# Attention of a vision tower put into one global order, with row maxima and denominators moved by transfers, the diagonal masked by Pool, and idle products in two early stretches

## The chip, the cores and the metric

The kernel runs on one core of a Trainium2 chip. The metric is the device time of one execution in microseconds, the median of several runs. Five engines work side by side and wait for each other on semaphores: TensorE (PE, with its weight loads shown as PEld), VectorE (DVE), ScalarE (ACT), GpSimd (POOL) and SyncE (SP), which here only issues transfers. Each engine takes its instructions strictly in the order in which the program lists them.

## The reference, cut to what matters

```python
h = tokens(x)                              # 4 x 1024 tokens of 64 channels
h = h + mixer(layernorm(h))
h = h + block(layernorm(h))

def block(x):                              # per batch: 4 heads, 2 key heads of 16 channels
    q, k, v = rope(rms(x) @ wq.T), rope(rms(x) @ wk.T), rms(x) @ wv.T
    scores = where(causal, q @ k.T / 4, -1e30)
    x = x + softmax(scores) @ v @ wo.T
    flat = rms(x)
    weights = top2(softmax(flat @ router_w.T))         # over 8 experts
    out = sum(weights[:, e] * ((silu(flat @ w1[e].T) * (flat @ w3[e].T)) @ w2[e].T) for e in range(8))
    return x + out
```

## The kernel before

Four batches of 1024 tokens are handled as two pairs (p), with 64 channels of either batch on 64 partitions each. Stages follow each other: tokens and mixer, norms, rotation of queries and keys, projection of the values (`values()`, L1107 on), attention, experts.

**Operands of attention.** Queries and keys are split in a high and a low part and stacked on 64 rows per key head in `QT` and `KT`, so that one product gives an exact score. SP does the stacking by 72 transfers, 12 of queries and 6 of keys for each batch, in the order of the batches (`stack_queries` L331, `stack_keys` L361), and then issues the loads of the experts' weights (L382 to L384).

**Row maxima.** The 40 "units" of a batch (`max_units`) are products of 128 queries with up to 512 keys; DVE reduces each to a column of row maxima (`find_max`, L878). The products wait for a free bank of a ring of four. When the units of a half (512 queries) are done, `split_max` (L884 to L895) writes the negated maxima in two parts, a "turn" (L1168) transposes them in eight small products, and `place_max` (L655) puts them into rows 32 to 35 and 96 to 99 of `QT` by four ACT instructions.

**Probabilities.** For each half and block j of 128 keys there are two "probability units" (L1213), one for each query head of a key head. Each makes two products in two banks, with a mask product ahead (L1208) where the block lies on the diagonal; ACT applies the exponential to each bank (L669). There are 12 blocks for each batch, 4 in half 0 and 8 in half 1, so 24 probability units for each batch and 96 in all. A value group (L1225) multiplies a block's four heads with the values; a column of ones in the values gives the denominators. `output_half` (L647) takes the result out.

**Denominators.** A product with `den_sel` (L1035) spreads a half's denominators, ACT takes logarithm and exponential (L618, L623), and DVE multiplies (L903).

**The order.** Batches follow each other, half 0 ahead of half 1. In PE's list the units of the next batch lie between the probability units of this one (`slots_until`). The chain of pair 0 (projection `wo`, variance, routing) stands in the last batch, where there are no units left; the chain of pair 1 is spread over the experts' stage. SP sends the tokens of pair 0 to the experts (L390, L391), stores the routing weights (L395) and loads them spread over partitions (L406, the gates) as soon as the chain has them.

Of the kernel before, what the change touches and what calls it, by code (L numbers as in the profile page):

```python
# [19 lines left out]
ALU = mybir.AluOpType  # L20
ACT = mybir.ActivationFunctionType
AX = mybir.AxisListType
F32 = mybir.dt.float32
# [31 lines left out]
          ("ident2", 64), ("expert_id", 8), ("eps5", 1), ("eps6", 1), ("eps56", 1), ("head_rows", 4)]  # L55
# [28 lines left out]
def ring_slots(units):  # L84

    first = sum(u[0] < 4 for u in units)
    slots, begin = [], []
    for b in range(BATCH):  # L90
        begin.append(len(slots))
        own = [("unit", b, i) for i in range(len(units))]
        own.insert(first + 2, ("turn", b, 0))
        if b >= 2:
            own.insert(9, ("den", b - 2, 1))
            own.insert(5, ("den", b - 2, 0))
        slots += own + [("turn", b, 1)]
    return slots, begin + [len(slots)], first
# [7 lines left out]
def vit_tower(nc, x, tok_W, params_d, dft_d, rope_d, masks_d, w1_d, w3_d, w2_d, out):  # L106
# [3 lines left out]
    slots, begin, FIRST = ring_slots(units)  # L110
    ready_at = slots.index(("turn", 0, 0)) + 1
    UNITS = 2 * PAIRS

    with ExitStack() as ctx:
# [14 lines left out]
        masks = sb("masks", [P, 6, P], BF16)  # L129
# [5 lines left out]
        khigh = sb("khigh", [P, TOK], F32R)  # L135
        klow = sb("klow", [P, TOK], F32R)
# [3 lines left out]
        negmax = sb("negmax", [P, 2, 4, P], F32R)  # L140
        w_dram = nc.dram_tensor("routing_weights", [EXPERTS, BATCH * TOK], F32, kind="Internal").ap()

# [51 lines left out]
        w_high, w_low = kt_flat[:, 0:NW], kt_flat[:, NW:2 * NW]  # L194
# [31 lines left out]
        keys_in = [sem(f"keys_in{b}") for b in range(BATCH)]; queries_in = [sem(f"queries_in{b}") for b in range(BATCH)]; maxima_placed = sem("maxima_placed")  # L226
# [3 lines left out]
        den_ready = sem("den_ready"); den_log = sem("den_log"); rden_ready = sem("rden_ready"); attn_ready = sem("attn_ready")  # L230
# [23 lines left out]
        NB = 2 * NG  # L254
        NHALF = NB // 3
        UNITS_BY, TURN_AT = 5, 6
        AHEAD = 31

        def slots_until(b, k):


            if k < NHALF:
                start = ready_at if b == 0 else begin[b] + ahead(b)
                if k < TURN_AT:
                    left = begin[b + 1] - 1 - start
                    return start + min(left, -(-left * (k + 1) // UNITS_BY))
                return begin[b + 1]
            if b == BATCH - 1:
                return begin[BATCH]
            return begin[b + 1] + -(-ahead(b + 1) * (k + 1 - NHALF) // (NB - NHALF))  # L270

        def ahead(b):
            return AHEAD + (2 if b >= 2 else 0)

        def logit_bank(m):
            return 4 + m % 3

        def slot_bank(*slot):
            return (0, 1, 2, 7)[slots.index(slot) % 4]
# [3 lines left out]
        for i, slot in enumerate(slots):  # L283
            if slot[0] != "unit" and i >= ready_at:
                n = next(n for n in range(BATCH * NB) if slots_until(*divmod(n, NB)) > i)
                ring_after.setdefault(n, []).append(slot)

        side_attn = [("wo", 0, 0, 7), ("wo", 0, 1, 8), ("var", 0, 0, 10), ("var", 0, 1, 11), ("den", 2, 0, 12),  # L290
                     ("route", 0, 0, 13), ("pick", 0, 0, 14), ("den", 2, 1, 15), ("pick", 0, 1, 15), ("pick", 0, 2, 16),
                     ("pick", 0, 3, 17), ("pick", 0, 4, 18), ("den", 3, 0, 19), ("turn", 0, 0, 20)]
# [5 lines left out]
        for i, beat in enumerate(side_attn):  # L298
            attn_at.setdefault((BATCH - 1, beat[3]), []).append(i)
# [1189 lines left out]
```

## Time and profile before

| | us |
|---|---|
| median of 3 runs | 519.32 (518.74 to 520.34) |
| profiled execution, its own time | 520.91 |
| its span, first to last instruction | 519.0 |
| PE busy | 426.2 (82%) |
| DVE busy | 276.8 (53%) |
| ACT busy | 244.1 (47%) |
| POOL busy | 87.0 (17%) |
| mean granted clock of PE | 0.906 |

Attention's first unit starts at 146.3 us, its first probability unit at 159.6, and its last value group ends at 336.4; the experts' stage fills the rest. Of the profiled time, 1.9 us lie outside the span. PEclk of 1.00 is 2.4 GHz and 0.50 is 1.2 GHz. Ends of PE's products are modelled, so a stream of products is best read from start to start.

### The profile page before, as it was taken

The page shows a single profiled execution, that of the slowest core. Times are in us where ns is not written, and L with a number is a line of the kernel's source. Part 1 is how long each engine was busy: PE and PEld are TensorE (multiplying, and loading weights), DVE is VectorE, ACT ScalarE, POOL GpSimd, SP SyncE. Part 2 cuts the span into 40 slices and gives each one's busy share as a digit, 9 for nine tenths or more (in the row PEclk, how much of TensorE's full clock was granted, in tenths as well). Part 3 has the DMA queues.
Part 4 walks back from the last instruction along what each step waited for, and adds up shares of the span by engine and source line. Part 5 has one row for each costly group of instructions (what it writes and reads, how often), then busy time and mean ns, then how long its engine had stood idle before and what let it go on. Part 6 is the DMA issues. An engine that isn't in the chain of part 4 may idle for free.

```text
span 519.0 us, 7683 instructions
## 1 busy us (share of the span) xinstructions
PE 426.2 (82%) x2974; PEld 218.3 (42%) x2974; DVE 276.8 (53%) x474; ACT 244.1 (47%) x455; POOL 87.0 (17%) x64
## 2 busy tenths in 40 slices
PE   2999867547997798888897868888888999999995
PEld 2665321122684454443443423333443444454452
DVE  0014636736765557557547834446675555555552
ACT  0026526057204367696677538774632343333331
POOL 9500000002400000000000214002420321221222
PEclk9999958679855879999979969999998999999998
DMA  8840002000456630000000001676080603300000
GB/s 306 354 164 1 0 0 71 11 1 0 81 96 102 103 85 2 2 1 1 1 1 0 3 1 32 134 172 155 9 165 4 174 11 98 76 4 9 11 0 21
DMA packets 13041, 31.98 MB, mean 62 GB/s; under 512 B 7229, under 2 KB 7485, under 8 KB 12493
## 3 DMA queue, kind: packets, MB, share of 16 engines
q1 hardware_dynamic: 8636, 29.52, 22.6%
q10 hardware_dynamic: 4368, 1.97, 1.4%
q8 instruction: 24, 0.39, 0.3%
q14 instruction: 13, 0.10, 0.1%
HBM read 21.39 MB, written 1.18 MB: 43 GB/s over the span
## 4 chain that ended last, share of the span: by engine, by line
PE 62%; DVE 15%; ACT 15%; issue 5%; DMA 1%; POOL 1%; POOLq 0%; DVEq 0%; SPq 0%; ACTq 0%
PE ps L1308 12%; PE ps L1338 10%; PE ps L1035 9%; PE ps L1225 6%; PE ps L1213 5%; PE ps L1029 5%; PE ps L1187 4%; ACT QT L655 3%; DVE work L998 3%; DVE small L878 3%; ACT early L669 3%; PE ps L1208 2%; PE ps L1168 2%; PE ps L1116 2%; PE ps L1350 2%
## 5 line engine op out<-in xcount | busy, mean ns | idle before, releaser
L878 DVE TENSOR_REDUCE small<-ps 128x1 f32<-128x512 f32 (+3 forms) x160 | 92.1, 631 | 57.6 <-PE ps L1187 56.6
L669 ACT ACTIVATE early<-ps 128x512 f32<-128x512 f32 (+3 forms) x192 | 83.2, 490 | 47.0 <-PE ps L1213 45.7
L704 ACT ACTIVATE early<-ps 128x512 f32<-128x512 f32 x96 | 56.4, 598 | 98.0 <-PE ps L1308 92.5
L1308 PE MATMUL ps<-QT,KT 64*128 64x512 f32 x576 | 85.6, 416 | 13.0 <-DVE work L998 7.4
L998 DVE TENSOR_TENSOR work<-early,ps 128x512 f32<-128x512 f32 x96 | 65.7, 687 | 47.2 <-PE ps L1308 24.9
L1035 PE MATMUL ps<-work,params 128*128 128x512 f32 (+2 forms) x120 | 62.3, 714 | 22.5 <-DVE work L775 12.2
L1308 PEld LDWEIGHTS ps<-QT,KT 64*128 64x128 f32 x576 | 51.5, 186 | 53.6 <-ACT early L704 26.8
L1338 PE MATMUL ps<-work,early 128*64 128x512 f32 x256 | 62.7, 611 | 0.8 <-DVE work L998 0.8
L1213 PE MATMUL ps<-QT,KT 64*128 64x512 f32 (+3 forms) x192 | 52.0, 449 | 7.4 <-ACT QT L655 6.0
L478 POOL TENSOR_TENSOR work<-work 128x512 f32<-128x512 f32 x24 | 30.8, 1282 | 144.6 <-DVE work L986 144.6
L1187 PE MATMUL ps<-KT,QT 64*128 64x512 f32 (+3 forms) x192 | 52.5, 453 | 0.3 <-DVE small L878 0.3
L1225 PE MATMUL ps<-early 128*32 128x512 f32 (+3 forms) x384 | 43.1, 523 | 0.9 <-ACT work L647 0.8
L1035 PEld LDWEIGHTS ps<-work,params 128*128 128x128 f32 (+2 forms) x120 | 19.2, 200 | 54.1 <-issue 25.0
L986 DVE TENSOR_TENSOR work<-ps,early 128x512 f32<-128x512 f32 x32 | 22.1, 691 | 32.0 <-PE ps L1338 32.0
L1208 PE MATMUL ps<-masks 64*128 64x128 bf16 x256 | 26.0, 229 | 12.7 <-ACT early L669 9.3
L1213 PEld LDWEIGHTS ps<-QT,KT 64*128 64x128 f32 x192 | 25.0, 201 | 25.3 <-ACT early L669 13.0
L1029 PE MATMUL ps<-early,spec 64*64 64x256 f32 x512 | 31.5, 403 | 0.8 <-DVE spec L729 0.8
L1187 PEld LDWEIGHTS ps<-KT,QT 64*128 64x128 f32 x192 | 30.3, 227 | 3.9 <-DVE small L878 3.1
L655 ACT ACTIVATE QT<-ps,params 4x512 fp32r<-4x512 f32 x32 | 21.8, 680 | 20.4 <-PE ps L1168 19.8
L1338 PEld LDWEIGHTS ps<-work,early 128*64 128x64 f32 x256 | 15.7, 138 | 31.7 <-issue 21.3
L1208 PEld LDWEIGHTS ps<-masks 64*128 64x128 bf16 x256 | 10.4, 96 | 41.3 <-ACT early L669 27.7
L461 POOL CAST KT<-work 128x1536 fp32r<-128x1536 f32 x1 | 1.5, 1464 | 156.1 <-PE ps L1187 156.1
(132 smaller groups left out, 414.6 us busy)
## 6 DMA issues: line engine op xcount, KB each, us to landing
early<-routing_weights SPq DMA_DIRECT2D x32, 256.0 KB, 6.1
early<-in_x SPq DMA_DIRECT2D x2, 2304.0 KB, 17.7
early<-in_x SPq DMA_DIRECT2D x2, 2048.0 KB, 12.6
QT<-high SPq DMA_DIRECT2D x32, 64.0 KB, 2.4
QT<-high SPq DMA_DIRECT2D x8, 256.0 KB, 4.7
QT<-low SPq DMA_DIRECT2D x8, 256.0 KB, 5.1
work<-in_rope SPq DMA_DIRECT2D x2, 512.0 KB, 4.8
QT<-low SPq DMA_DIRECT2D x16, 64.0 KB, 2.5
```

Of the source, the lines that this page charges most:

```text
L669: act.activation(PT[:, G % 4, 2 * g + a, 0:w], ps[:, logit_bank(2 * n + g), 0:w], ACT.Exp, scale=float(HD) ** -0.5).then_inc(probs_ready, 1)
L704: act.activation(silu1[:, n % 4, :], ps[:, n % 2, :], ACT.Silu).then_inc(silu_ready, 1)
L878: dve.tensor_reduce(dst, src, AX.X, ALU.max).then_inc(maxed, 1)
L998: dve.tensor_tensor(hid[:, n % 6, :], silu1[:, n % 4, :], ps[:, 2 + n % 2, :], ALU.mult).then_inc(hid_ready, 1)
L1029: mm = pe.matmul(ps[CHAN * q:CHAN * (q + 1), 2 * hf + half, 0:256], spec[rows, r, :], xb[rows, t:t + 3 * STRIDE + 1:STRIDE, :], start=r == ...
L1035: return pe.matmul(ps[rows, bank, :], lhsT, rhs, start=True, stop=True)
L1187: mm = pe.matmul(ps[:, bank, at:at + ns * P], QT[rows, b, h % 2, P * tb:P * (tb + 1)], KT[rows, b, P * s0:P * (s0 + ns)], start=not diag, ...
L1208: pe.matmul(ps[:, banks[g], 0:P], ident_of[rows_of(g), part, :], mask_st[rows_of(g), part, :], start=part == 0, stop=False, skip_group_che ...
L1213: pe.matmul(ps[:, banks[g], 0:t1 - t0], KT[rows_of(g), b, P * j:P * (j + 1)], QT[rows_of(g), b, a, t0:t1], start=not diag, stop=True, skip ...
L1225: mm = pe.matmul(ps[32 * h:32 * h + 32, 3, t0 - HALF * half:HALF], V[:, b, j, h // 2, :], PT[:, G % 4, h, 0:t1 - t0], start=(j == 0), stop ...
L1308: return pe.matmul(ps[:, bank, :], w[rows, q, i, :], cut(t[k // 2], k % 2)[rows], start=term == 0, stop=term == 2)
L1338: mm = pe.matmul(ps[rows, 4 + m % 2, :], w2[:, m % EPAIRS, i + odd, :], hid[:, (3 * m + i) % 6, :], start=i == odd, stop=i == odd + 1)
```

## The change

Eight halves are handled in one order over all batches, (batch, half): (0,0) (1,0) (0,1) (1,1) (2,1) (3,1) (2,0) (3,0), numbered k = 0 to 7. Units, probability units and value groups stand in a written list, `ORDER`: s is a slot (a unit, a turn or a step of the chain of pair 0), p a probability unit, v a value group. The first 24 units (half 0 of batches 0 and 1) and turn 0 come ahead of the first probability unit. A turn stands six units behind its half's last unit. The ring of slots has three banks; probability units have two pairs of banks.

A turn now gives eight rows. ACT copies them to `placing` in one instruction, and SP sends them into `QT` by four transfers of two rows each. These calls stand in SP's list behind the stacking of all four batches and the loads of the experts' weights. The denominators are spread by four transfers for each half, and Pool does the multiplication. Mask products of probability units go; Pool sets the entries over the diagonal to zero behind the exponential (`affine_select`), and the value group waits for it. One exponential covers both banks of a probability unit. The split of the experts' weights moves to probability unit 52 on Pool, its parts of pair 0's tokens to unit 75. In SP's list the transfers of pair 0's tokens come behind the last half's denominators. `keep_clock()` is a bf16 product of 512 columns into a bank nobody reads: one behind every other value product, and one behind each slot ahead of the first probability unit.

```diff
+HALVES = [(0, 0), (1, 0), (0, 1), (1, 1), (2, 1), (3, 1), (2, 0), (3, 0)]
+TURN_LAG = 6
+SPLIT_AT = 52
+DEN_LAG = 9
+CHAIN_AT = {('wo', 0, 0): 34, ('wo', 0, 1): 62, ('var', 0, 0): 66, ('var', 0, 1): 67, ('route', 0, 0): 74, ('back', 0, 0): 86}
+ORDER = ("25s 2p 3s 2p s p s p 2s 2s p s v 2s v s p s p s v s p 2s v p s p 2s p 2s p s v p 2s v 2s v 16s 2p s v 2s p 2s p "
...
             sp.dma_start(w2.rearrange("p q s o -> p (q s o)"), w2_d).then_inc(w2_in, 16)
+            def maxima_to_queries(k):
+                b, half = HALVES[k]
+                sp.wait_ge(max_staged, k + 1)
+                for h in range(HEADS):
+                    r = CHAN * (h // 2) + 32
+                    sp.dma_start(cut(QT[r:r + 2, b, h % 2, :], half).bitcast(F32),
+                                 placing[2 * h:2 * h + 2, k % 2, :].bitcast(F32)).then_inc(max_placed[k % 2], 16)
+            def denominators(k):
+                b, half = HALVES[k]
+                sp.wait_ge(o_out, k + 1)
...
+                for h in range(HEADS):
+                    sp.dma_start(cut(rden, k % 2)[32 * h:32 * h + HD],
+                                 cut(attn_o[b], half)[32 * h + HD:32 * h + 2 * HD]).then_inc(den_in[k % 2], 16)
+            moves = [(-1, maxima_to_queries, 0)]
...
+            for n, move, k in sorted(moves, key=lambda m: m[0]):
+                move(k)
+            denominators(LATE)
             for p in range(PAIRS):
                 sp.wait_ge(split3, 2 * (p + 1))
...
+            def over_denominators(k):
...
+                pool.tensor_tensor(o, o, cut(rden, k % 2), ALU.mult).then_inc(attn_ready, 1)
+            def mask_probs(G):
+                pool.wait_ge(probs_ready, 2 * G + 2)
+                at = PT[:, G % 4, :, 0:P]
+                pool.affine_select(at, at, [[0, HEADS], [1, P]], ALU.is_ge, 0.0, base=0, channel_multiplier=-1).then_inc(masked, 1)
...
+            def place_max(k):
+                act.wait_ge(max_turned, k + 1)
...
+                act.activation(placing[:, k % 2, :], ps[0:2 * HEADS, slot_bank("turn", k, 0), :], ACT.Copy).then_inc(max_staged, 1)
...
+                act.wait_ge(logits_t, n + 1)
+                act.activation(PT[:, G % 4, a::2, 0:w], ps[:, bank:bank + 2, 0:w], ACT.Exp,
                                scale=float(HD) ** -0.5).then_inc(probs_ready, 1)
...
+            def keep_clock():
+                pe.matmul(ps[:, 5, :], masks[0:CHAN, 0, :], masks[0:CHAN].rearrange("p m s -> p (m s)"), start=True, stop=True)
...
                 if a == 0 and j == 0:
-                    pe.wait_ge(maxima_placed, 8 * b + 4 * half + 4)
+                    pe.wait_ge(max_placed[k % 2], 16 * HEADS * (k // 2 + 1))
...
-                for part in range(2 if diag else 0):
-                    for g in range(KV):
...
+                pe.wait_ge(probs_ready, 2 * G + 2)
+                if P * j >= HALF * half:
+                    pe.wait_ge(masked, sum(P * groups[q][1] >= HALF * groups[q][0] for _, q in steps[:G + 1]))
```

## Rows read from the trace of the kernel before

**Rows 1.** Busy time by stage: length, PE, PEld, DVE, ACT, POOL, PEclk, DMA share, GB/s.

```profile
221.20:247.30 26.10, 22.87 (x204) 10.98 (x204) 18.27 (x34) 20.41 (x43) 0.00 (x0) 1.00 0.00 1
...
260.00:288.80 28.80, 25.78 (x204) 12.36 (x204) 18.45 (x34) 20.49 (x43) 0.00 (x0) 0.88 0.01 1
288.80:305.70 16.90, 10.32 (x116) 6.38 (x112) 10.28 (x16) 8.79 (x19) 4.91 (x2) 0.80 0.01 2
```

**Rows 2.** Costliest groups of the page: busy us, mean ns, idle before and releaser.

```profile
L878 DVE TENSOR_REDUCE small<-ps 128x1 f32<-128x512 f32 (+3 forms) x160 | 92.1, 631 | 57.6 <-PE ps L1187 56.6
L669 ACT ACTIVATE early<-ps 128x512 f32<-128x512 f32 (+3 forms) x192 | 83.2, 490 | 47.0 <-PE ps L1213 45.7
...
L478 POOL TENSOR_TENSOR work<-work 128x512 f32<-128x512 f32 x24 | 30.8, 1282 | 144.6 <-DVE work L986 144.6
...
L461 POOL CAST KT<-work 128x1536 fp32r<-128x1536 f32 x1 | 1.5, 1464 | 156.1 <-PE ps L1187 156.1
```

**Rows 3.** Timeline of SP's issues, 125 to 185 us: start, us, line.

```profile
154.74 0.59 SPq L366 DMA_DIRECT2D KT<-khigh  x1
...
180.71 0.58 SPq L384 DMA_DIRECT2D early<-in_w  x1
```

**Rows 4.** Transfers issued from 179 to 187 us: KB each, median us to landing.

```profile
early<-in_w SPq DMA_DIRECT2D x1, 512.0 KB, 5.7
KT<-khigh SPq DMA_DIRECT2D x1, 64.0 KB, 2.4
```

**Rows 5.** Timeline, 126 to 170 us: values, first maxima placed, sixteen maxima.

```profile
136.34 10.31 PE L1116 MATMUL ps<-params,work 64*128 64x32 f32 x61 [1.14 <-DVE work L847]
...
156.69 2.80 ACT L655 ACTIVATE QT<-ps,params 4x512 fp32r<-4x512 f32 x4 [8.43 <-PE ps L1168]
...
161.00 9.13 DVE L878 TENSOR_REDUCE small<-ps 128x1 f32<-128x512 f32 x16 [5.34 <-PE ps L1187]
```

**Rows 6.** Timeline of PE at full clock, 208 to 214 us.

```profile
208.51 0.28 PE L1208 MATMUL ps<-masks 64*128 64x128 bf16 x4
...
208.61 0.47 PE L1213 MATMUL ps<-QT,KT 64*128 64x512 f32 x2
...
208.92 0.40 PE L1182 MATMUL ps<-masks 64*128 64x256 bf16 x4
...
212.50 0.28 PE L1182 MATMUL ps<-masks 64*128 64x128 bf16 x3
...
213.15 1.07 PE L1225 MATMUL ps<-early 128*32 128x512 f32 x8
```

**Rows 7.** Chain of waits: one fp32 product of 512 columns (a denominator's), in two passes.

```profile
228.47 1.05 PE ps L1035 x2
```

**Rows 8.** Timeline of PE: turn and first scores of batch 2's half 1.

```profile
256.03 1.13 PE L1168 MATMUL ps<-params,negmax 128*128 128x128 f32 x8 [0.52 <-DVE negmax L895]
...
260.04 0.80 PE L1213 MATMUL ps<-QT,KT 64*128 64x512 f32 x2 [1.99 <-ACT QT L655]
```

**Rows 9.** Timeline: DVE's split of maxima beside Pool's split of weights.

```profile
297.09 3.45 POOL L463 TENSOR_TENSOR KT<-work,KT 128x1536 fp32r<-128x1536 f32 x1
297.30 3.36 DVE L895 SCALAR_TENSOR_TENSOR negmax<-small,negmax 128x8 fp32r<-128x8 f32 x2
```

**Rows 10.** Timeline of the end of attention and the experts' start.

```profile
321.23 0.51 SPq L390 DMA_DIRECT2D QT<-high  x1
...
323.10 1.31 SPq L391 DMA_DIRECT2D QT<-low  x1
...
336.30 1.66 PE L1308 MATMUL ps<-QT,KT 64*128 64x512 f32 x9
...
339.71 10.09 SPq L406 DMA_DIRECT2D early<-routing_weights  x16
...
348.55 0.68 DVE L986 TENSOR_TENSOR work<-ps,early 128x512 f32<-128x512 f32 x1
```

**Rows 11.** Transfers issued from 320 to 330 us: KB each, median us to landing.

```profile
QT<-low SPq DMA_DIRECT2D x4, 256.0 KB, 5.0
```

More of the change, by code:

```diff
@@ L81, in max_units @@
     return units
[L84 to L98, printed above, removed]
+HALVES = [(0, 0), (1, 0), (0, 1), (1, 1), (2, 1), (3, 1), (2, 0), (3, 0)]
@@ L109, in vit_tower @@
     NU, NG = len(units), len(groups)
-    slots, begin, FIRST = ring_slots(units)
-    ready_at = slots.index(("turn", 0, 0)) + 1
+    slots, pe_work, slots_until, steps, dens_at = ring_plan(units, groups)
+    unit_order = [slot[1:] for slot in slots if slot[0] == "unit"]
+    maxed_by = {k: max(i for i, (b, u) in enumerate(unit_order) if (b, units[u][0] // 4) == half) + 1
+                for k, half in enumerate(HALVES)}
+    first_unit = {min(i for i, (b, u) in enumerate(unit_order) if (b, units[u][0] // 4) == half): k
+                  for k, half in enumerate(HALVES)}
+    NSTEP = len(slots_until)
     UNITS = 2 * PAIRS
@@ L272, in ahead @@
[L272 to L276, printed above, removed]
         def slot_bank(*slot):
-            return (0, 1, 2, 7)[slots.index(slot) % 4]
+            return slots.index(slot) % 3
         ring_after = {}
         for i, slot in enumerate(slots):
-            if slot[0] != "unit" and i >= ready_at:
-                n = next(n for n in range(BATCH * NB) if slots_until(*divmod(n, NB)) > i)
+            if slot[0] != "unit":
+                n = next(n for n in range(NSTEP) if slots_until[n] > i)
@@ L315, in vit_tower @@
                 continue
[L316 removed]
+            bank = 7 if name == "back" else 6 + c
             side_before.append(last_on.get(bank))
@@ L883, in split_max @@
                 if half:
                     settle(dve.tensor_tensor(maxima[:, 1], maxima[:, 1], maxima_far, ALU.max))
-                if b:
-                    dve.wait_ge(max_turned, 2 * b - 1 + half)
-                parts = negmax[:, half].rearrange("p j (g m) -> p j g m", g=KV)[:, :, :, 32:36].rearrange(
-                    "p j g (a part) -> p part g a j", part=2)
-                most = maxima[:, half].rearrange("p (g a) j -> p g a j", g=KV)
-                if not b and not half:
-                    dve.wait_ge(pads_blank, 8)
@@ L1171, in max_slot @@
                     return
-                if i == 0:
+                if kind != "unit":
+                    chain(kind, b, i, bank)
+                    return
+                if unit_order.index((b, i)) in first_unit:
                     pe.wait_ge(keys_in[b], 16 * 3 * KV)
```

515 lines of the change are left out of this document (276 added, 239 removed), and 3 rows, old and new, of the table ORDER.

## Prediction

> **What bounds the kernel now.** I first read the table by stage. From 221.2 to 247.3, a half of sixteen probability units with the next batch's units between them, PE is busy 22.9 us of 26.1, DVE 18.3 and ACT 20.4: PE sets the pace. The same counts (x204) took 28.8 us from 260.0 on, at a granted clock of 0.88 [rows 1]. The costliest groups come next: the maxima are 92.1 us of DVE, the exponentials 83.2 us of ACT [rows 2], both under the 190 us of attention. Then the timeline where PE is idle: at each half the next scores wait for a turn (1.13 us) and four placements on ACT; of the 2.8 us of these [rows 5], 2.0 leave PE idle [rows 8]. The worst is 288.8 to 305.7, where PE is busy 10.3 us of 16.9 [rows 1]. Last I read SP's issues, since the change gives SP new work: it is issuing without a pause from 131.5 to 181.3, and again at the end of attention [rows 3, 10].
>
> **The first probability unit.** Maxima now reach `QT` by SP. `maxima_to_queries(0)` stands behind 72 stacking transfers and three loads, the last of which is issued at 180.71 and takes 0.58 us [rows 3]; nothing there waits for attention, so this time stays. Four issues at some 0.62 us each: the last starts at 183.2, and a small transfer lands 2.4 us after its issue [rows 4], at 185.6. The load ahead on the same queue takes 5.7 us to land [rows 4], so until 186.4; if the small ones are held behind it, 187. The bounds are 185.6 and 188; I take 187, because those transfers follow the largest one in the same queue. The Trainium skill (DMA: Bandwidth & Descriptors, Queues, rings and completion order) says that descriptors of one ring are consumed in their order; by it the landing is 187, by the 2.4 us alone 185.6, and no row here shows two such transfers apart. Before, the first unit ran right behind the placements, which end at 159.5 [rows 5]. Batch 1's keys are issued until 155.3 [rows 3], so the 24 early units (some 7 us a dozen, as sixteen wide ones took 9.1 [rows 5]) and turn 0 are done by about 170 even if the values take longer. That slack of 15 us hides the idle products: 16 in `values`, beside 10.3 us [rows 5], and 25 in the slots. Each is at least 0.21 us (512 columns at 2.4 GHz) and at most the 0.43 of half clock, so at most 18 us, mostly under DVE's maxima. They gain nothing either, as PE then stands idle up to 187.
>
> **From there to probability unit 16.** P0 to P7 are bound by ACT. A bank's exponential costs about 0.6 us at 512 columns; the mean of 0.49 over all widths [rows 2] makes a double one about 0.9, between 0.8 and 1.0. After unit 5 comes turn 1: 1.13 us [rows 8], one ACT copy (0.68, as one placement now [rows 5]), then 3 x 0.62 + 2.4 = 4.3: 6.1 us. P8 starts at about 187 + 11.5. From slot 36 to turn 2 at slot 60 are 24 steps, nearly all DVE's: 9.13 / 16 = 0.57 us each [rows 5], 0.6 with the gaps, so 14.4 us. Turn 2 takes 6.1 again, with six units (3.7 us) to cover it, and the split ahead of it 0.7. P16 starts at 187 + 11.5 + 14.4 + 6.9 = 219.8; with another 0.7 for turns and bank changes 220.5 (range 215 to 224). Before, at 221.2, 80 units, 32 probability units and 15 value groups were done; now 64, 16 and 7.
>
> **From P16 to the last value group.** Prices at full clock, start to start [rows 6]: a pair of products 0.31 (208.61 to 208.92); the masks ahead 0.10 (208.51 to 208.61); two masked units 0.65; so a unit 0.32 masked and 0.16 not, 0.26 on average as 24 of 40 are masked; a value group of 512 columns 1.0, narrower ones 0.78, 0.57 and 0.36 in proportion. A wide fp32 product is 1.05 [rows 7], a turn 1.13 [rows 8]. Tested on 221.2 to 247.3: 32 units 8.3, 16 pairs 5.1, masks 0.8, values 6.7, two denominators 2.1, turn 1.1: 24.1, of 26.1; the rest is the stop for placements in its middle.
> Now by sixteen probability units each (pairs 5.1): P16 to P31: 26 units 6.8, values 6.1, turn 1.1: 19.1. P32 to P47: 30 units 7.8, values 7.3, a projection 1.05, turn: 22.4. P48 to P63: 24 units 6.2, values 6.1, projection, turn: 19.6. P64 to P79: 16 units 4.2, values 5.9, two variances 2.1, routing 2.3 (sixteen small products, as two turns), two turns 2.3: 21.9. P80 to P95: narrow pairs 4.0, values 7.1, one transposition 0.3: 11.4. Sum 94.4. ACT (some 15 us a stretch) and DVE (30 units 18 us, chain 3) stay under it.
> To add: turns 3, 4 and 5 have 4 to 5 us of work to cover 6.1, together 4.7; half clock after two long stops, 28.8 - 26.1 = 2.7 each [rows 1], less where DVE is the bound, so 4.5; the last exponential, Pool's mask and the last value group 2.5. Pool's mask (four heads of 128 columns) is not in the trace: its nearest rows are a cast of 1536 columns in 1.46, so 0.5 for a third, and a two-operand step of 512 in 1.28 [rows 2]. I take 1.0, nearer to the latter; three blocks in buffers hide it except at the very end. Attention ends at 220.5 + 94.4 + 4.7 + 4.5 + 2.5 = 326.6 instead of 336.3. Pool's other moves, the eight multiplications and the token parts, have no one waiting close behind.
>
> **The start of the experts.** Before, the tokens went out at 321.2, under attention, and the experts' first product ran right behind it [rows 10]. Now SP has `denominators(7)` ahead of them, which wait for the last result: ACT copy 0.7, four issues 2.5, then the four transfers of batch 0, whose last starts 1.9 us after the first [rows 10] and lands 5.0 later [rows 11]: 10.1, so 336.7. Work that hid them is gone. Behind them SP issues batch 1's tokens, the weights' stores (8 x 0.62) and the gates; first gates come about 24 us after attention's end, 14 after the experts start, where DVE used the first at 348.55, 12.2 after [rows 10]: up to 1.9 us. PE also starts cold: 0 to 2.7. The last denominator's product leaves PE, -1.05. I take +2.5 for the three.
>
> **Sum.** 519.0 + (336.7 - 336.3) + 2.5 = 521.9 span, 523.8 with the 1.9 around it; the profiled execution lay 1.6 over the median, so a median of 522.2.
>
> **Rivals.** *A denser body.* Stops behind turns cost nothing, the clock stays up and DVE runs its 0.57 in the first stretch: -4.7 - 4.5 - 2 - 1 = 12 us less, 510. For it: no probability unit waits for ACT's placements. Against: each turn needs three engines and a transfer.
> *The start is not bound by SP.* If maxima 0 landed when they are ready, at 170, 17 us go: 505. Against: the place in SP's list.
> *Pool's masks bind.* They do from the point where one takes more than a block of the last eight gets, 11.4 / 8 = 1.4 us. At 2.6 each, eight blocks give 9.6 more: 532. Against: both neighbouring rows lie under 1.4 for their widths; for: none of them is this operation.
> *Pool holds DVE's splits.* Two steps of L895, 0.17 us each elsewhere, lasted 3.36 beside Pool's 3.45 [rows 9]. Pool now has 32 masks and more in attention; if each of seven splits is held by one Pool step of up to 1.3, 7 us: 529. The Trainium skill (SBUF — State Buffer, Who interferes with whom) says that a DVE instruction with two SBUF inputs contends with a Pool instruction that reads SBUF, and a reduction never does; by that rule, which the row bears out, the maxima stay free and only the splits are exposed.
>
> **How the numbers follow.** Forecast 0.50, its own range 514 to 529 (first stretch +-4, prices +-5%, experts' start +-2.5); denser body 0.27; start free 0.04; masks bind 0.12; splits held 0.07. Runs tell changes over 0.3% (517.8 to 520.9) from none. Faster: 0.27 + 0.04 + 0.07 of the forecast's low end, 0.38. Same: 0.13, all from the forecast. Slower: 0.30 + 0.12 + 0.07 = 0.49. The range takes in the denser body and the masks: 508 to 532.
>
> **What would show it.** First L1213-like product at 187, with PE idle from about 170 and SP's small transfers right behind the weights' loads. PE idle for 2 us or so ahead of units 8, 16 and 48; attention's end near 327; then 10 us of idle PE behind it while SP issues. A first probability unit before 180, tokens landing before attention ends, or masks over 1.4 us would prove me wrong.

## The result, and the profile after

The changed kernel took 533.08 us (median, 531.2 to 537.35), the kernel before 519.03 us beside it (516.53 to 520.34): a ratio of 1.029 (95% interval 1.021 to 1.037), so slower. The profiled execution took 531.79 us, its span 530.1, at a mean granted clock of 0.870. The forecast was 522.2 with a range of 508 to 532: the direction of the number was right, its size was not. In e3, e5, e7, e8, e13 and e15, below, one execution each ran in a slower state, which the medians include and the ratios leave out; without it e3's median is 503.70 us instead of 505.93, 29.4 us under the kernel after.

The timeline of SP's issues in the kernel after shows the queue that answers to [rows 3]:

```profile
129.03 1.25 SPq L350 DMA_DIRECT2D QT<-high  x2
...
172.02 3.68 SPq L380 DMA_DIRECT2D KT<-kparts  x6
175.75 0.60 SPq L396 DMA_DIRECT2D work<-in_w  x1
176.39 0.60 SPq L397 DMA_DIRECT2D work<-in_w  x1
177.04 0.59 SPq L398 DMA_DIRECT2D early<-in_w  x1
177.67 2.54 SPq L406 DMA_DIRECT2D QT<-placing  x4
...
329.58 8.21 SPq L418 DMA_DIRECT2D work<-work  x8
337.83 0.59 SPq L434 DMA_DIRECT2D QT<-high  x1
...
346.15 6.08 SPq L439 DMA_DIRECT2D routing_weights<-early  x8
353.46 10.68 SPq L450 DMA_DIRECT2D early<-routing_weights  x16
```

Attention's first maxima go out at 177.67, right behind the stacking and the weights. The tokens go out at 337.83, where [rows 10] have them at 321.23. PE's timeline shows what each costs:

```profile
160.78 0.48 PE L1294 MATMUL ps<-KT,QT 64*128 64x512 f32 x1
183.45 1.22 PE L1313 MATMUL ps<-QT,KT 64*128 64x512 f32 x4 [22.19 <-DMA QT<-placing]
...
315.19 0.85 PE L1329 MATMUL ps<-early 128*32 128x384 f32 x8 [1.54 <-POOL early L512]
...
320.36 0.30 PE L1350 MATMUL ps<-params,spec 128*128 128x128 f32 x1 [0.88 <-DVE spec L1042]
...
320.99 1.93 PE L1329 MATMUL ps<-early 128*32 128x512 f32 x8
...
327.70 0.44 PE L1313 MATMUL ps<-QT,KT 64*128 64x384 f32 x2 [0.63 <-ACT early L757]
...
332.22 2.46 PE L1329 MATMUL ps<-early 128*32 128x384 f32 x24
345.14 0.81 PE L1390 MATMUL ps<-QT,KT 64*128 64x512 f32 x2 [10.46 <-DMA QT<-low]
```

PE idles 22.2 us ahead of the first probability unit and 10.5 us ahead of the experts' first product (L1390). Between them its idle times are short, but the value group at 320.99 and the last ones, from 332.22, run slowly: at 320.99 eight products of 512 columns take 1.93 us, where [rows 6] have 1.07. The table by stage has the columns of [rows 1]; the stages are first unit to unit 8, first unit to unit 16, unit 64 to unit 81, and unit 81 to the last value group:

```profile
183.45:195.79 12.34, 12.11 (x50) 5.30 (x50) 5.85 (x9) 5.65 (x9) 2.55 (x4) 0.50 0.01 3
183.45:217.90 34.45, 31.91 (x172) 14.78 (x173) 24.46 (x43) 12.56 (x20) 5.10 (x8) 0.70 0.02 6
287.60:315.98 28.38, 24.88 (x187) 12.49 (x188) 19.77 (x38) 19.15 (x27) 8.43 (x9) 0.94 0.03 7
315.98:334.68 18.70, 15.06 (x115) 5.32 (x111) 3.89 (x11) 12.73 (x22) 6.64 (x10) 0.82 0.07 16
```

(The last two stages meet at unit 81. Unit 80's products start at about 313.2, right behind unit 79's, and PE then waits 1.54 us for the mask ahead of the value group at 315.19. All stages below have the same marks.)

And the page's costliest groups, in answer to [rows 2]:

```profile
L968 DVE TENSOR_REDUCE small<-ps 128x1 f32<-128x512 f32 (+3 forms) x160 | 92.8, 632 | 68.4 <-PE ps L1294 67.6
...
L757 ACT ACTIVATE early<-ps 128x1024 f32<-128x1024 f32 (+3 forms) x96 | 73.7, 809 | 66.8 <-PE ps L1313 66.2
...
L512 POOL TENSOR_SCALAR_AFFINE_SELECT early<-early 128x512 f32<-128x512 f32 x32 | 20.4, 641 | 141.2 <-ACT early L757 141.2
```

The maxima cost what they did. The exponentials, taken two banks at a time, cost 73.7 us of ACT instead of 83.2. A mask costs Pool 0.64 us.

The body of attention did get shorter. Before, 176.8 us lay between the first probability unit, right behind the placements at 159.5 [rows 5], and the experts at 336.30 [rows 10]; now 151.2 lie between the first unit and the last value group. Part of this is work moved ahead: 24 units stand before the first probability unit, where 12 stood. In sum, the first unit is 24.0 us later (183.45 against 159.5), attention 25.6 shorter, the experts wait 10.5 behind it, and their stage is 2.3 longer (185.0 against 182.7): 11.1 us more.

### The profile page after: what moved, and what is told of

It is laid out like the page before. It is cut to its first block, busy times and chain, and to the rows that moved or that the text cites. A ratio compares the mean times of both kernels' runs of the same rounds, so it can differ in the third digit from the quotient of the medians.

```text
span 530.1 us, 7267 instructions
## 1 busy us (share of the span) xinstructions
PE 424.0 (80%) x2743; PEld 213.4 (40%) x2743; DVE 273.5 (52%) x458; ACT 216.7 (41%) x335; POOL 117.3 (22%) x103
## 4 chain that ended last, share of the span: by engine, by line
PE 50%; DVE 12%; SPq 11%; ACT 10%; issue 9%; DMA 5%; POOL 2%; POOLq 0%; DVEq 0%; ACTq 0%
PE ps L1390 12%; PE ps L1420 10%; PE ps L1124 7%; SPq L350 5%; PE ps L1118 4%; PE ps L1329 4%; DVE work L1087 4%; PE ps L1294 3%; PE ps L1313 3%; SPq L380 3%; ACT early L757 2%; DMA QT<-placing 2%; PE ps L1432 2%; DVE small L968 2%; DMA work<-in_tok_W 1%
## 5 line engine op out<-in xcount | busy, mean ns | idle before, releaser
L968 DVE TENSOR_REDUCE small<-ps 128x1 f32<-128x512 f32 (+3 forms) x160 | 92.8, 632 | 68.4 <-PE ps L1294 67.6
L1390 PE MATMUL ps<-QT,KT 64*128 64x512 f32 x384 | 82.7, 442 | 23.2 <-DMA QT<-low 10.5
L757 ACT ACTIVATE early<-ps 128x1024 f32<-128x1024 f32 (+3 forms) x96 | 73.7, 809 | 66.8 <-PE ps L1313 66.2
L1313 PE MATMUL ps<-QT,KT 64*128 64x512 f32 (+3 forms) x192 | 48.3, 451 | 28.7 <-DMA QT<-placing 25.1
L1294 PE MATMUL ps<-KT,QT 64*128 64x512 f32 (+3 forms) x192 | 64.2, 448 | 4.1 <-DVE small L968 2.4
L1390 PEld LDWEIGHTS ps<-QT,KT 64*128 64x128 f32 x384 | 40.3, 193 | 62.0 <-issue 28.5
L1124 PE MATMUL ps<-work,params 128*128 128x512 f32 (+2 forms) x104 | 50.3, 687 | 16.2 <-DVE work L862 9.9
L512 POOL TENSOR_SCALAR_AFFINE_SELECT early<-early 128x512 f32<-128x512 f32 x32 | 20.4, 641 | 141.2 <-ACT early L757 141.2
L1329 PE MATMUL ps<-early 128*32 128x512 f32 (+3 forms) x384 | 46.0, 559 | 1.5 <-POOL early L512 1.5
L1313 PEld LDWEIGHTS ps<-QT,KT 64*128 64x128 f32 x192 | 23.9, 207 | 56.0 <-issue 29.2
L1390 PE MATMUL ps<-QT,kparts 64*128 64x512 f32 x192 | 41.3, 409 | 0.0
L1294 PEld LDWEIGHTS ps<-KT,QT 64*128 64x128 f32 x192 | 33.0, 213 | 17.1 <-DVE small L968 10.1
L1075 DVE TENSOR_TENSOR work<-ps,early 128x512 f32<-128x512 f32 x32 | 22.1, 691 | 30.4 <-PE ps L1420 29.5
L1124 PEld LDWEIGHTS ps<-work,params 128*128 128x128 f32 (+2 forms) x104 | 16.3, 193 | 45.6 <-issue 18.1
L1289 PE MATMUL ps<-masks 64*128 64x128 bf16 (+1 forms) x192 | 28.0, 249 | 2.9 <-DVE small L968 1.4
L1118 PEld LDWEIGHTS ps<-early,spec 64*64 64x64 f32 x512 | 19.2, 138 | 12.9 <-issue 4.4
```

The lines of the kernel that those rows point to most:

```text
L757: act.activation(PT[:, G % 4, a::2, 0:w], ps[:, bank:bank + 2, 0:w], ACT.Exp, scale=float(HD) ** -0.5).then_inc(probs_ready, 1)
L968: dve.tensor_reduce(dst, src, AX.X, ALU.max).then_inc(maxed, 1)
L1118: mm = pe.matmul(ps[CHAN * q:CHAN * (q + 1), 2 * hf + half, 0:256], spec[rows, r, :], xb[rows, t:t + 3 * STRIDE + 1:STRIDE, :], start=r == ...
L1124: return pe.matmul(ps[rows, bank, :], lhsT, rhs, start=True, stop=True)
L1294: mm = pe.matmul(ps[:, bank, at:at + ns * P], QT[rows, b, h % 2, P * tb:P * (tb + 1)], KT[rows, b, P * s0:P * (s0 + ns)], start=not diag, ...
L1313: mm = pe.matmul(ps[:, bank + g, 0:t1 - t0], KT[rows_of(g), b, P * j:P * (j + 1)], QT[rows_of(g), b, a, t0:t1], start=True, stop=True)
```

## The experiments

The theory behind the first four: SP's list, which now carries attention's small transfers behind others, sets both ends of attention, and these two ends are the whole loss; the rival: the body of attention is longer and the ends are hidden.

**e1, the start.** The first two maxima go ahead of most of the stacking; nothing else changes.

```diff
-            for b in (2, 3):
-                stack_queries(sp, b)
-                stack_keys(b)
+            maxima_to_queries(0)
+            stack_queries(sp, 2)
+            maxima_to_queries(1)
+            stack_keys(2)
+            stack_queries(sp, 3)
+            stack_keys(3)
```

> The changed kernel with one edit in SP's list: the copies of maxima 0 go out ahead of the stacking of batch 2, those of maxima 1 behind batch 2's queries; nothing else moves. Theory (SP's order holds the first probability unit): it runs at 163 to 166 us instead of 183.5, PE's long idle stretch goes, and the first section keeps its length of some 34 us, so the time falls by 16 to 20 us, to 513 to 517. Rival (the early part is bound by DVE's maxima and by the units' order, the wait for SP only covers it): the first unit moves but unit 16 hardly does, under 5 us gained.

Measured: 514.68 us, ratio to before 0.991 (0.989 to 0.992), 18.4 us under the kernel after. SP's issues in it:

```profile
149.79 2.49 SPq L380 DMA_DIRECT2D KT<-kparts  x4
161.80 2.46 SPq L389 DMA_DIRECT2D QT<-placing  x4
```

The first unit stands at 165.51 instead of 183.45, 3.7 us behind the first of these issues; in the kernel after it was 5.8 (177.67 to 183.45), behind the weights' loads. The rest keeps its length: first unit to last value group 152.1 us against 151.2.

**e2, the end.** Pair 0's tokens and the stores of its routing weights stand in the list where they are ready, not behind the last denominators.

```diff
+            moves += [(84.5, tokens_out, 0), (92.5, store_weights, 0)]
             for n, move, k in sorted(moves, key=lambda m: m[0]):
                 move(k)
             denominators(LATE)
             for p in range(PAIRS):
+                if p:
+                    tokens_out(p)
+                    store_weights(p)
```

> The changed kernel with one edit at the end of SP's attention list: the tokens of pair 0 go out behind the denominators of half 5, and the routing weights are stored behind those of half 6, so both lie ahead of the last half's denominators. Theory (the experts wait for the tokens, which stand behind the last result): the 10.5 us of idle PE between attention and experts go and the experts' stage loses its cold start, 9 to 12 us less, 521 to 524. Rival (the gates or the last denominators bind next): 3 to 6 us less, with DVE waiting for gates at its first scaled product.

Measured: 522.56 us, ratio 1.008 (1.005 to 1.011), 10.5 us under the kernel after. PE's stop ahead of the experts shrank from 10.46 to 2.5 us.

**e3, both.**

> Both edits of SP's list together. Theory: the two losses are independent, the gains add, 26 to 31 us, so 502 to 507, below the kernel before at 519. Rival (attention's body is what is slow): 515 to 525.

Measured: 505.93 us (502.25 to 511.27), ratio 0.974 (0.968 to 0.979): 27.2 us under the kernel after, where the single gains add to 28.9. Two places in one queue turn this change from slower to faster. In its profiled execution PE's longest wait between 266 and 320 us is the experts' first product (L1400), for the inverse of the seventh half's denominators:

```profile
PE ps L1323 <- ACT early L767: 3.1, 7, 0.8
PE ps L1400 <- ACT work L704: 2.2, 1, 2.2
PE ps L1339 <- POOL early L522: 1.5, 1, 1.5
PE ps L1299 <- ACT work L709: 1.3, 1, 1.3
```

(Columns of this view: who waited for whom, us in all, times, longest.)

**e4, no idle products.** The kernel after without `keep_clock` in the values and in the slots ahead of the first unit (no result depends on them).

> The changed kernel without its idle products (16 in the value projection, 25 behind the early slots); they feed nothing. Theory (they lie in the slack ahead of SP's transfers, and PE is idle and cold again when those land): same time within 1 us, the granted clock from 138 to 165 us back at 0.5, the first probability unit still at 183 to 184. Rival (they keep the clock up where it counts): 2 to 5 us slower without them.

Measured: 530.57 us, ratio 1.022 (1.017 to 1.027) against 1.029 (1.021 to 1.037); the intervals overlap. The granted clock from 138 to 165 us fell from 0.75 to 0.50, as expected, and the first unit stood at 182.62. Taken out of e3 as well (**e8**), where the start is no longer held by SP:

> The version with both SP orders mended, without the idle products in the value projection and in the slots ahead of the first probability unit. Where SP's list held the first probability unit to 183, leaving them out moved nothing that I could read (530.6 against 533.1). Now the chain of values, units, turn, placement sets that unit's time (164.0), and the values took 137.5 to 147.7. Theory (their work now lies on the path): 16 products of 0.43 at half clock in the values and 25 of 0.2 to 0.4 in the slots, of which the maxima on DVE hide the latter: -1 to -5 us. Rival (they hold the clock for what follows): PE stays at half clock longer in the first units, and the time is 1 to 4 us longer.

Measured: 505.69 us, ratio 0.973 (0.965 to 0.981), against 0.974: the same. The first unit stood at 163.46 against 164.01. In e4 the theory (same time) stands, as far as its spread (528.8 to 534.77) can tell; in e8 neither theory nor rival held. These products neither cost nor gave anything that can be told.

**The last 32 units.** The two ends account for the time over 519, but not for my error: attention from unit 64 on took 47.1 us where I had priced 35.8, and 45.9 in e3. The stages of e3:

```profile
269.83:296.63 26.80, 23.29 (x186) 11.96 (x186) 19.65 (x38) 19.14 (x27) 8.42 (x9) 1.00 0.03 7
296.63:315.75 19.12, 15.09 (x115) 5.17 (x111) 3.89 (x11) 11.47 (x20) 6.63 (x10) 0.82 0.57 124
```

Two measures of what can be told here: e3's own times are spread over 9 us, and six traces whose lists are alike from unit 64 on (the kernel after, e1, e2, e3, e4, e8) took 45.3 to 47.1 us from there to the last value group, 18.4 to 20.2 of them from unit 81. Three edits to e3, each at one suspected cause. e5 puts idle products between the last units:

```diff
                     prob_unit(n)
+                    if n == 78:
+                        pe.wait_ge(rdiff, 1)
+                    if n >= 78:
+                        keep_clock(0)
```

> The version with both SP orders mended (505.9 median, its profiled run 502.25), plus one idle product of 512 bf16 columns behind each of probability units 78 to 95, into a bank of PSUM that nothing uses any more. It asks whether half clock in the last units is what made them longer than I had priced. In that version PE ran at half clock from 301.0 to 304.5 and from 311.4 to 315.7, each after PE had stood idle several times, and value groups of 512 columns took 1.9 us instead of 1.06 there: some 3.5 us lost. Theory (the clock is the larger part): the 18 products cost at most 18 x 0.21 = 3.8 us of PE, most of it in the 3.1 us in which PE waits for exponentials anyway; the value groups stay at 1.06 and the experts' first products start at full clock: -2 to -4 us. Rival (PE's waits for ACT are the larger part and the clock follows from them, and idle products only fill): within 1 us, or up to 2 us longer.

Measured: 504.57 us, ratio 0.971 (0.964 to 0.978); no gain against e3 that their spreads would show. From unit 81 on:

```profile
296.64:314.72 18.08, 16.65 (x130) 6.28 (x126) 3.88 (x12) 11.74 (x21) 6.40 (x9) 0.91 0.60 129
```

The clock there rose from 0.82 to 0.91, PE was busy 16.7 us instead of 15.1, and the stretch was 1.0 us shorter, less than like traces differ. The 2 to 4 us of the theory did not come, and the experts' first product waited 3.0 us for the inverse instead of 2.2. The rival (within 1 us, or longer) fits better; one trace does not settle it.

**e6** moves Pool's additions to H (`base`) out of the masks' way:

```diff
             over_denominators(LATE)
+            for c in range(2):
+                base(0, c)
```

> The version with both SP orders mended, with Pool's two additions of pair 0 to H (1.28 us each, behind unit 74) moved behind the last multiplication of attention. It asks what Pool's queue ahead of the masks costs. In that version Pool is busy without a pause from 288.2 to 297.0, the mask for value group 37 is done at 295.7 and PE stands idle 1.5 us for it; five of DVE's small steps beside these sums take 0.6 to 1.2 us instead of 0.3. Theory (Pool's queue is late there): the mask comes 2.5 us earlier, PE's wait for it goes, and DVE's steps shrink: -1.5 to -2.5 us. Rival (the next wait, for exponentials or for DVE's weights ahead of the transposition, takes its place): 0 to -0.7 us.

Measured: 505.14 us, ratio 0.974 (0.968 to 0.980). No change: the stretch from unit 64 to 81 took 26.8 us as in e3, half clock (0.94 instead of 1.00) in the place of the wait. The rival holds. That the wait is gone says little by itself: it is gone in e1, e4 and e8 too, with Pool's list as it was, where PE came to that value group later by the same half clock.

**e7** moves batch 1's tokens behind the seventh half's denominators (`tokens_out(0)` at 84.5, `tokens_out(1)` at 92.2):

> The version with both SP orders mended, with batch 1's four token transfers moved behind the transfers of the seventh half's denominators, so that only batch 0's four stand ahead of these. It asks what SP's list costs at the start of the experts: there PE waits 2.2 us for the inverse of these denominators (their transfers are issued from 311.5, though the half's values were copied at 310.6, and the issues take 3.6 us instead of 2.4). Theory: issue starts at 310.6 and takes 2.5, so the experts start 1.5 to 2 us earlier. Rival (the landing of the transfers, not their issue, sets it): within 0.5 us.

Measured: 508.46 us, ratio 0.978 (0.970 to 0.985), no gain. Its trace is of its longest execution (512.49 us), so its stages are not compared here; the same order of the list is in e12, whose trace suggests why.

**e9** gives ACT's side work in the last units to DVE:

```diff
+                dve.reciprocal(cut(rden, k % 2), cut(rden, k % 2)).then_inc(rden_ready, 1)
...
+                dve.tensor_copy(cut(attn_o[b], half), ps[:, 7, :]).then_inc(o_out, 1)
```

> The version with both SP orders mended, with ScalarE's side work in the last sixteen units given to DVE, which is busy 6.7 us of 22.1 there: the inverses of the sixth and seventh denominators (a logarithm and an exponential of 0.63 us each on ACT; one reciprocal on DVE) and the copies of the last two halves' results (0.60 us each). It asks which engine bounds unit 80 to the last value group. I had priced that stretch by PE, at 11.4 + 2.5 us; it takes 22.1 in that version (293.7 to 315.8), and PE waits for exponentials ten times. ACT is busy 13.2 us there, more than the PE work that I had priced. Theory (ACT with its latency is the bound): ACT loses 3.7 us, the last value group ends 2 to 4 us sooner after the first probability unit (151.7 us in that version), and the inverse that the experts wait for no longer stands behind exponentials. Rival (the alternation of product, exponential, mask and value group is the bound, and side work only fills ACT's own gaps): within 1 us.

**e10** adds a third pair of banks for the last units:

```diff
-                bank = 3 + 2 * (n % 2)
+                bank = 3 + 2 * (n % 2) if n < 80 else (3, 5, 0)[(n - 80) % 3]
...
+                elif n > 82:
+                    pe.wait_ge(probs_ready, n - 2)
```

> The version with both SP orders mended, with a third pair of PSUM banks for the probability products from unit 80 on (banks that the ring of three no longer uses), so that PE may run two units ahead of ACT instead of one. It asks whether the alternation between PE and ACT is what stretches the last sixteen units. Theory (the alternation is): PE's seven waits for exponentials, 3.1 us in all, go, PE stands idle less and falls to half clock less, so the value groups of 1.9 us return to 1.06: -3 to -5 us from unit 80 to the last value group. Rival (ACT's own work or the order of the value groups is the bound, so PE waits as long one unit later): within 1 us.

(The 22.1 us in these expectations begin at 293.7, with the row of units 79 and 80, ahead of the wait for the mask; from unit 81 on e3 takes 19.1.) Measured: e9 507.61 us, ratio 0.981 (0.976 to 0.985); e10 503.69, 0.974 (0.969 to 0.979). From unit 81 on they took 16.3 and 16.4 us, from unit 64 on 44.7 and 43.2, both under the 45.3 to 47.1 of the unchanged lists, e9 barely; neither gained time against e3 that can be told. In e9 the experts' first product waits 6.7 us for DVE's reciprocal. By its tile's rows:

```profile
L1063 DVE RECIPROCAL work<-work x2: 3352/3352/3353, 306.9 to 318.9; 128x512 f32<-128x512 f32 x2
```

3.35 us, against 1.26 for ACT's logarithm and exponential: 2.1 us of that wait. The rest is the denominators' transfers, for which DVE itself waited until 318.91. In e10 the wait moved. Its waits of PE from 293 to 320 us:

```profile
PE ps L1405 <- ACT work L704: 4.5, 1, 4.5
PE ps L1328 <- ACT early L767: 1.6, 3, 1.0
```

What PE saved on exponentials (3.1 to 1.6 us) it spent at the experts' first product (2.2 to 4.5).

**e11** combined e6, e7, e9 and e10:

> The version with both SP orders mended, with everything that is meant to shorten the end: ACT's side work on DVE, the third pair of banks, Pool's two additions behind attention, and batch 1's tokens behind the seventh half's denominators. One at a time, Pool's additions and the tokens' order moved the trace from first probability unit to the experts' first product by 0.7 us each (154.0 to 153.2 and 153.2). Theory (several things are late together in the last units, and each edit alone meets the next): the sum is larger than the single gains, -4 to -8 us against 505.9, so 498 to 502. Rival (none of them is the bound: half clock after the unavoidable stops is): 504 to 506.

Measured: 504.70 us, ratio 0.975 (0.970 to 0.979): nothing gained, with both reciprocals in it. The theory falls.

**e12** takes that wait's own chain apart: e10, with the halves' last two results copied by DVE, the tokens as in e7, the transposition at unit 88 instead of 86, and e6.

> The version with both SP orders mended and the third pair of banks, with the seventh half's chain to the experts shortened as well: its result is copied by DVE (0.63 us, as measured) as soon as its last value group ends, batch 1's tokens stand behind its denominators, the transposition of the routing weights stands two units later (PE waited 1.6 us for them), and Pool's additions stand behind attention; the inverses stay on ACT, since DVE's reciprocal took 3.35 us. With the third pair alone, attention ended 148.7 us after its first probability unit instead of 151.7, but the experts began at 153.3 instead of 154.0, since they wait for the inverse of these denominators, whose transfers SP issued at 311.96 behind eight token transfers, 1.5 to 2 us late, and which ACT had ready 6.2 us after that. Theory (that chain is the bound of the experts' start): copy at 310.0, transfers issued from 310.5, landed at 314.3, inverse at 315.6: experts 150.5 to 151.5 us after the first probability unit, -2 to -3 us against 503.7. Rival (the chain only meets the token transfers' landing or the wait for ACT again): 153, no change.

Measured: 504.89 us, ratio 0.977 (0.972 to 0.983). The experts began 149.3 us after the first unit instead of e10's 153.3, more than the theory asked, and the time did not move: the experts' stage took 188.3 us instead of 182.5 in e3. ACT's timeline in it shows why:

```profile
321.09 0.60 ACT L809 ACTIVATE early<-ps 128x512 f32<-128x512 f32 x1 [0.68 <-PE ps L1420]
321.71 1.28 ACT L814 ACT_TABLE_LOAD   x1
326.54 0.63 ACT L709 ACTIVATE work<-work 128x512 f32<-128x512 f32 x1 [3.55 <-DMA work<-work]
```

The last half's denominators go over SP behind tokens and stores, and ACT stands at their logarithm with all later activations of the experts behind it. e7 has the same order, and the same stop of ACT in its trace, 4.26 us.

**e13** applies the third pair of banks to the kernel after itself, where nothing behind attention can hide a gain:

> The kernel after the change as it was predicted, with one edit: a third pair of PSUM banks for the probability products from unit 80 on. There, the tokens and the last denominators are issued only behind the last value group, 10.4 us ahead of the experts' first product, so a sooner end of attention can't be swallowed by another wait. It asks how much of the 11 us by which the last 32 units missed my price is the alternation between PE and ACT. Theory (the alternation is the largest single part): from unit 80 on 3 us less, as the trace of the mended version with three pairs showed (22.1 to 17.8 by the same marks, 3.0 from first unit to the end), so 529 to 531 against 533.1. Rival (the stretch ahead of unit 80, with half clock and a late mask, holds most of it): within 1 us.

Measured: 531.81 us, ratio 1.026 (1.020 to 1.031), against 1.029 (1.021 to 1.037): the same. From unit 81 on it took 18.9 us against 18.7, and from unit 64 on 45.7, within the spread of the unchanged lists. The 3 us of the theory did not show in this kernel: the clock in that stretch was 0.73, where e10 had 0.92: PE stood idle 2.9 us instead of 3.6 and ran slowly for more of the rest. So what e10 took off that stretch can't be put down to the banks alone; part of it may be the clock that it got.

**e14** is e12 with the second variance (`('var', 0, 1)`) at unit 69 instead of 67:

> As the one with the shortened end, and with the second variance of pair 0 two probability units later (69 instead of 67), Pool's and DVE's steps on it with it. PE waited 1.3 us at the third slot behind the first variance, because ACT's logarithm and exponential on that bank stood between its long exponentials. It asks whether two variances close together in the ring of three banks cost this wait. Theory: the wait halves or goes, and half clock behind it (296.8 to 301 in the kernel after) with it: -1 to -3 us between units 64 and 80. Rival (the wait goes to the second variance's own bank, two units later): within 0.5 us.

Measured: 511.04 us, ratio 0.987 (0.983 to 0.991), 6 us longer. The wait moved to the routing product, and grew. PE's waits from unit 64 to 81:

```profile
PE ps L1375 <- DVE work L1026: 2.6, 1, 2.6
PE ps L1314 <- ACT work L718: 1.7, 2, 1.0
```

The routing slot at unit 74 needs the second variance's results: that chain has no slack there. The stretch took 31.8 us at a clock of 0.84, against 25.2 at 1.00 in e12: 2.3 us more of idle PE, and the rest half clock.

**e15**, the last: e12, with SP's list once more in the order of need.

```diff
-            moves += [(84.5, tokens_out, 0), (92.2, tokens_out, 1), (92.5, store_weights, 0)]
+            moves += [(84.5, tokens_out, 0), (92.5, store_weights, 0)]
...
                     if b == 1:
+                        tokens_out(1)
                         sp.wait_ge(pv_done, NG * BATCH)
```

> As the one with the shortened end (e12), with SP's list once more in the order of need: routing weights' stores right behind the seventh half's denominators, then the last half's denominators, the gates of batch 0, and only then batch 1's tokens. In e12 attention ended 149.4 us after the first probability unit and the experts' first product followed at once, yet the experts' stage took 188.3 us instead of 182.5 in the version with the two mended orders: ACT stood 3.55 us, and PE 4.9 us behind it, at the logarithm of the last half's denominators, whose transfers SP issued at 322.0 behind four token transfers and eight stores, though their half was copied by 316. Theory (SP's list swallowed the gain a second time): issued by 316 to 318.5 and landed 2 us later, the logarithm waits for nothing, and the experts' stage returns to 182.5 to 184.5 us: span 498 to 500, 4 to 5 us under e12's. Rival (another wait, such as the gates or batch 1's tokens, takes its place): 502 to 504.

Measured: **497.66 us, ratio 0.958 (0.954 to 0.962)**, 7.2 us under e12, 35.4 under the kernel after and 21.5 under the kernel before. SP's list at the end in it:

```profile
303.34 0.59 SPq L434 DMA_DIRECT2D QT<-high  x1
...
307.39 3.14 SPq L421 DMA_DIRECT2D work<-work  x4
310.58 5.18 SPq L440 DMA_DIRECT2D routing_weights<-early  x8
316.99 2.44 SPq L421 DMA_DIRECT2D work<-work  x4
319.48 5.96 SPq L463 DMA_DIRECT2D early<-routing_weights  x8
325.49 0.60 SPq L434 DMA_DIRECT2D QT<-high  x1
```

The last half's denominators are issued at 316.99 instead of 322.04, and the experts' stage took 181.1 us instead of 188.3. The two stages, e12's ahead of e15's:

```profile
315.20:503.50 188.30, 163.40 (x929) 81.11 (x925) 100.96 (x158) 71.97 (x119) 50.99 (x40) 0.95 0.29 66
315.70:496.80 181.10, 159.62 (x929) 78.97 (x925) 100.89 (x158) 71.95 (x119) 51.46 (x40) 0.98 0.31 72
```

PE is idle 3.4 us less and busy 3.8 less, at the higher clock. So e12's gain was taken back by one entry of SP's list, the last half's denominators behind tokens and stores: one edit gave it back. In e10 the seventh half's denominators stood behind eight token transfers, and the experts waited for their inverse; e12 removed that wait by four edits together, and no run shows the share of each. Nor does any run have e15's list without the edits to the end of attention.

## Why the prediction was wrong in size

Term by term, against the profiled execution (span 530.1; I had 521.9):

- **First unit**: 187 predicted, 183.45 measured, with PE idle ahead of it and the transfers issued right behind the weights' loads, as foretold. SP's chain began at 129.03 instead of 131.5 and its maxima were issued from 177.67, where I had 180.7 + 0.6: that is nearly all of the 3.5 us. The pace was right (four in 2.54 us). From the first issue to the unit took 5.8 us with the large load ahead in the queue and 3.7 without it, in e1: the load held the small transfers for some 2 us, where I had allowed 1.4 (187 instead of 185.6). The Trainium skill (DMA: Bandwidth & Descriptors, Queues, rings and completion order) says that descriptors of one ring are consumed in their order; the trace agrees, with these 5.8 us against 3.7.
- **To unit 16**: 33.5 predicted, 34.45 measured, in part by luck. I had units 0 to 7 bound by ACT; up to unit 8 PE was busy 12.1 of 12.3 us, at a granted clock of 0.50, and ACT 5.7. PE at half clock happened to take what I had priced for ACT and a turn (11.5). PE's stops of 2 us ahead of units 8, 16 and 48 did not show either: behind the first unit, its four waits for maxima add up to 2.9 us.
- **Unit 16 to 64**: 70.3 with stops and half clock, 69.7 measured, at a granted clock of 0.95 and with PE busy 63.9.
- **Unit 64 to the last value group: 35.8 predicted, 47.1 measured. This is the step that failed**, a term of the sum that was mis-sized. From the rows above: half clock took up to (1 - 0.94) x 28.4 + (1 - 0.82) x 18.7 = 5.1 us (an estimate that counts idle time at half clock too); PE was idle 3.5 + 3.6 = 7.1 us, where I had allowed 2.5 at the end; and the work itself, 24.88 + 15.06 less those 5.1, came to 34.8 where I had priced 33.3. I had written that ACT and DVE stay under PE's price. In sums over sixteen wide units they do, but in the last sixteen I had PE at 11.4 us and ACT at "some 15": ACT was busy 12.7 in the fifteen from unit 81 on, more than the PE price that I used. e9 and e10, which relieve ACT or loosen its alternation with PE, both had this stretch 2.7 us or more under e3's, at a clock of 0.90 and 0.92 instead of 0.82; e13, at 0.73, did not. With e10's banks, e13 and e15 took 45.7 and 45.2 us from unit 64 on, no less than some of the unchanged lists. So ACT's part is supported and not settled. From unit 64 to 81 the waits for Pool's mask (1.5), for a variance's bank (1.3) and for `flat` (0.6) were none of my terms: I had called Pool's other moves harmless, and the mask that PE waited for stood behind five of its operations of 1.28 us. e12, with two of them moved, has no such wait and took 25.2 us there at full clock, where e3, also at full clock, took 26.8. How the half clock divides between causes stays open: no edit removed it alone, and e5, which filled the gaps, had that stretch 1.0 us shorter and no gain in its time that can be told.
- **Attention's end to the experts**: 10.1 predicted, 10.46 measured.
- **The rest of the span**: 185.2 predicted (182.7 and the 2.5 for gates and clock), 185.0 measured.

The differences add up: -3.5 + 0.9 - 0.6 + 11.3 + 0.4 - 0.2 = 8.3, the 8.2 of the span. The remaining 2.7 between 522.2 and 533.08 is the profiled execution's own place: I had taken it as 1.6 us over the median, and it lay 1.3 under it.

Of the rivals, the denser body did not happen. A start free of SP did not happen either, but the price that I gave it (17 us) is what e1 measured (18.4). Pool's masks, which I had bounded from 0.5 to 1.28 us, took 0.64; the one that PE waited for was late by Pool's queue, not by its own length. DVE's splits of maxima beside Pool grew, as [rows 9] had warned, but in one place, to 0.97 and 1.22 us, beside the same operations of Pool; the maxima stayed at 92.8 us. My range ended at 532 because it took these rivals one at a time; the half clock of the last stretch, 5 us, stood in none of them.

One more thing that I had in my hands: I had counted both of SP's stops, and priced them at some 17 and 10 us of idle PE, but only ever as parts of a sum. That they were free to remove, by the order of one list, was in the same rows.

## What to carry to other kernels

When a change gives an in-order queue new work, write its whole list with the time at which each entry is ready and the time at which someone needs it; an entry that is ready early and needed late ahead of one that is the other way round is the first thing to mend. Here the order of one list was worth 27 us of 533, and 7 more once the end of attention had been shortened (e12 to e15); before that, an earlier end of attention (e10) and an earlier start of the experts (e12) gained nothing. Price a stretch by the largest of the engines' sums in that stretch, not by the engine that bound the kernel's middle, and add its idle time and half clock as terms of their own where the units get short.

## What the runs showed of the hardware

- A granted clock below full comes as stretches at the lower level. Unit 64 to 81 took 26.8 us at 1.00 in e3, and 28.4 at 0.94 in the kernel after, with the same waits: 28.38 x 0.06 = 1.7 us.
- Filling PE's gaps in the last units raised the clock there (0.82 to 0.91) and shortened the stretch from 19.1 to 18.1 us, less than like traces differ (18.4 to 20.2), with no gain in the kernel's time; idle products in the first units made no difference that these runs can tell.
- DVE's reciprocal of 128x512 fp32 took 3.35 us, five times a copy (0.63) and more than twice a logarithm and an exponential on ACT (1.26). On Pool, a select by affine mask over 128x512 took 0.64, half of its two-operand sums (1.28).
- SP issues one small transfer about every 0.62 us (four in 2.54). The eight token transfers of 256 KB took 8.3 us to issue (337.83 to 346.1) instead of the 5 of that pace, and the four small ones right behind such transfers in e3 3.58 instead of 2.43.
